# A decoder layer on one core: the order of all engines' calls and of SyncE's transfers, replaced by another order

## What was changed

No instruction is added, removed or altered. Only the lists are other: the table `USES` (which use of PSUM goes to which space, and in what order), the list of SP's DMAs, and the lists of TensorE, ScalarE, VectorE and GpSimd. SP's list begins (`+` added, `-` removed):

```diff
             load_wk()
             load_rope()
+            load_wq()
+            load_xT(1)
             load_other_xT()
-            load_xT(1)
-            load_wq()
             first_image_low(0, 1)
             first_image_high(0, 0)
             first_image_low(0, 0)
             load_first_k()
+            first_image_low(1, 1)
             load_q(0)
             first_image_high(1, 1)
-            first_image_low(1, 1)
             swap(2)
+            first_image_low(1, 0)
             first_image_high(1, 0)
-            first_image_low(1, 0)
             load_k(1)
             load_q(1)
             swap(3)
+            other_diag_heads()
             load_cross()
+            images_high(2)
+            images_low(2)
             load_ctxT()
             swap(4)
             load_x()
-            images_high(2)
-            images_low(2)
-            other_diag_heads()
+            images_low(3)
+            load_k(2)
             load_q(2)
-            load_k(2)
+            swap(5)
             images_high(3)
-            images_low(3)
+            swap(6)
             load_ffn()
-            swap(5)
+            images_high(4)
+            images_low(4)
             load_q(3)
             load_k(3)
...
             load_qx(1)
+            qx_image_low(2)
             images_low(7)
+            qx_image_high(2)
             images_high(7)
-            qx_image_high(2)
-            qx_image_low(2)
+            load_kx(2)
+            load_qx(2)
+            qx_image_high(3)
+            qx_image_low(3)
             load_q(7)
-            qx_image_high(3)
-            load_qx(2)
-            qx_image_low(3)
             load_k(7)
```

ScalarE's list begins:

```diff
+            load_first_xT()
             load_wv()
-            load_first_xT()
             warm_up()
             first_high(0, 1)
+            first_image_high_k()
             v_copy(1)
-            first_image_high_k()
+            v_copy(0)
             first_high(0, 0)
+            qk_copy(2)
+            first_high(1, 1)
+            v_copy(6)
+            load_other_first_k()
             v_copy(2)
```

```diff
             ffn_up(5, 0)
             pvx_transposes(7)
+            ffn_up(5, 1)
             x2_transposes(6)
-            ffn_up(5, 1)
             att2_transposes(7)
+            ffn_up(6, 1)
             dense(7)
-            ffn_up(6, 1)
             ffn_down(5)
             ffn_up(6, 0)
             x2_transposes(7)
+            ffn_down(6)
             ffn_up(7, 0)
-            ffn_down(6)
             ffn_up(7, 1)
             ffn_down(7)
```

More of the change, by code:

```diff
@@ L430, in _ @@
             load_x()
-            images_high(2)
-            images_low(2)
-            other_diag_heads()
+            images_low(3)
+            load_k(2)
             load_q(2)
-            load_k(2)
+            swap(5)
             images_high(3)
-            images_low(3)
+            swap(6)
             load_ffn()
-            swap(5)
+            images_high(4)
+            images_low(4)
             load_q(3)
             load_k(3)
-            images_high(4)
             kx_image()
-            images_low(4)
+            images_low(5)
             images_high(5)
-            swap(6)
+            qx_image_high(0)
+            swap(7)
+            qx_image_low(0)
             load_kx(0)
-            images_low(5)
-            qx_image_low(0)
-            qx_image_high(0)
             load_qx(0)
             load_q(4)
+            load_k(4)
+            load_kx(1)
+            images_low(6)
+            images_high(6)
+            qx_image_low(1)
+            qx_image_high(1)
+            load_q(5)
             other_kx_heads()
[L454 to L457, removed]
             load_k(5)
[L459 to L463, removed]
             load_q(6)
@@ L757, in _ @@
             first_proj(0, 0)
-            v_proj(0)
             v_proj(1)
             first_proj(1, 1)
+            v_proj(0)
+            qk_proj(2)
+            first_proj(1, 0)
+            v_proj(6)
+            qk_proj(4)
+            v_proj(3)
             v_proj(2)
+            v_proj(5)
+            qk_proj(5)
             qk_proj(3)
[L763 to L766, removed]
+            v_proj(7)
             qk_proj(6)
-            qk_proj(4)
@@ L769, in _ @@
-            v_proj(5)
-            v_proj(4)
-            v_proj(7)
+            max_scores(0, 1, 1)
             max_scores(0, 0, 0)
+            max_scores(0, 1, 0)
             max_scores(0, 0, 1)
[L774 to L778, removed]
             qk_proj(7)
             max_scores(0, 2, 1)
+            max_scores(0, 3, 0)
+            max_transposes(0, 0)
+            max_scores(0, 3, 1)
@@ L781, in _ @@
             exp_scores(0, 0, 0)
+            max_transposes(0, 1)
+            v_proj(4)
             max_scores(0, 2, 0)
             exp_scores(0, 0, 1)
-            max_scores(0, 3, 0)
+            exp_scores(0, 1, 1)
             max_scores(1, 2, 0)
-            max_transposes(0, 1)
             max_transposes(0, 2)
-            exp_scores(0, 1, 1)
             max_scores(1, 1, 0)
+            max_scores(1, 1, 1)
+            max_transposes(0, 3)
             exp_scores(0, 2, 0)
-            max_scores(1, 1, 1)
@@ L806, in _ @@
+            max_transposes(1, 2)
             max_transposes(1, 0)
             vx_proj(1)
+            exp_scores(1, 1, 0)
+            exp_scores(1, 0, 1)
+            max_scores(1, 3, 0)
             pv(0, 1)
+            exp_scores(1, 2, 1)
             max_scores(2, 1, 0)
-            max_transposes(1, 2)
-            exp_scores(1, 0, 1)
+            max_transposes(1, 3)
+            max_scores(2, 0, 1)
             exp_scores(1, 2, 0)
-            max_scores(2, 0, 1)
-            exp_scores(1, 2, 1)
+            exp_scores(1, 0, 0)
@@ L832, in _ @@
             max_scores(3, 2, 0)
+            max_transposes(2, 0)
+            qx_proj(0)
+            max_scores(3, 2, 1)
+            max_transposes(2, 3)
+            exp_scores(2, 0, 1)
             max_transposes(2, 2)
-            max_scores(3, 2, 1)
-            qx_proj(0)
-            exp_scores(2, 0, 1)
             max_scores(3, 0, 0)
+            max_transposes(2, 1)
+            max_scores(3, 3, 0)
             pv_transposes(1)
-            max_transposes(2, 3)
-            max_scores(3, 3, 0)
-            max_transposes(2, 1)
             exp_scores(2, 2, 1)
@@ L847, in _ @@
             max_scores(3, 1, 1)
+            exp_scores(2, 0, 0)
             max_transposes(3, 2)
-            exp_scores(2, 0, 0)
             max_transposes(3, 0)
@@ L854, in _ @@
             pv(2, 0)
+            exp_scores(3, 2, 0)
             max_scores(3, 3, 1)
             pv(2, 1)
-            exp_scores(3, 2, 0)
             maxx_scores(0, 1)
@@ L894, in _ @@
             exp_scores(4, 2, 0)
+            max_scores(5, 0, 0)
+            x1_transposes(2)
             max_transposes(4, 3)
-            max_scores(5, 0, 0)
             exp_scores(4, 1, 1)
@@ L1345, in _ @@
             exp(4, 2, 0)
+            x1T_copy(2)
             maxT(4, 3)
@@ L1677, in _ @@
             first_low(1, 0)
+            reduce(0, 1, 1)
             reduce(0, 0, 0)
@@ L1681, in _ @@
             split_max(0, 0)
-            reduce(0, 1, 1)
+            reduce(0, 3, 0)
+            split_max(0, 1)
             reduce(0, 3, 1)
@@ L1798, in _ @@
             reduce(7, 0, 0)
+            normalize2(0)
+            reduce(3, "x", 1)
             split_max(7, 0)
-            reduce(3, "x", 1)
             stats1(5)
             reduce(3, "x", 0)
+            normalize1(5)
             reduce(7, 1, 0)
             reduce(7, 2, 0)
-            normalize1(5)
+            split_maxx(3)
+            split_max(7, 1)
             attention2(1)
-            split_max(7, 1)
             reduce(7, 2, 1)
             split_max(7, 2)
-            split_maxx(3)
             reduce(7, 3, 0)
@@ L2000, in place_v @@
                     ).then_inc(v_placed[b % 2], 1)
+            clear_rows()
+            clear_v()
             clear_diag()
-            clear_qx()
-            clear_kx()
-            clear_rows()
-            rope_cosine(2)
-            rope_sine(2)
-            clear_v()
-            rope_sum(2)
-            rope_cosine(3)
-            place_v(1)
-            qk_high(2)
+            clear_kx()
+            rope_cosine(2)
+            place_v(0)
+            rope_sine(2)
+            rope_sum(2)
+            qk_high(2)
+            place_v(1)
+            rope_cosine(3)
+            qk_low(2)
+            clear_qx()
             rope_sine(3)
-            place_v(0)
-            qk_low(2)
             rope_sum(3)
```

492 lines of the change are left out of this document (238 added, 254 removed), and 43 rows, old and new, of the table USES.

## What the kernel has to compute

```python
x = _layernorm(x + attn(x, ...))          # q, k, v = x @ W + b; rotary on q and k; softmax; no output projection
x = _layernorm(x + xattn(x, ctx, mask))   # 16 heads over 64 context rows, additive mask * -1e9, dense projection
x = _layernorm(x + relu(x @ W1 + b1) @ W2 + b2)   # 128 -> 512 -> 128
```

## Baseline

| | |
|---|---|
| median of 3 runs | 246.56 us (246.34 to 247.43) |
| the profiled execution's own time | 245.99 us |
| its span, first to last instruction | 244.2 us |
| busy: PE / DVE / ACT / POOL | 219.4 / 180.7 / 158.1 / 98.7 us |
| share of the span | 90% / 74% / 65% / 40% |
| DMA | 28.08 MB, mean 115 GB/s |
| granted TensorE clock | 1.000 |

### Its profile

The page is one execution under the profiler, slowest core; times in us unless marked ns, Lnnn a source line. Parts: engine busy times, 40 slices in busy tenths (PEclk is TensorE's granted clock), DMA queues, the critical chain, the costliest instruction groups (busy, mean ns, idle before and its releaser), DMA issues.

```text
span 244.2 us, 5502 instructions
## 1 busy us (share of the span) xinstructions
PE 219.4 (90%) x1744; PEld 168.0 (69%) x1744; DVE 180.7 (74%) x387; ACT 158.1 (65%) x306; POOL 98.7 (40%) x131
## 2 busy tenths in 40 slices
PE   5998788899887989999999699999999999999881
PEld 3786455576565766675677496797977789988670
DVE  6466999689999799798997289763815866656553
ACT  2168687485288378796487589598983855656430
POOL 9804971928386405542004405101504551234341
PEclk9999999999999999999999999999999999999999
DMA  6167849583855520614702622030121324100011
GB/s 219 71 210 244 239 127 307 158 264 103 309 166 154 167 77 20 226 31 139 250 0 52 209 78 72 0 81 6 42 65 41 101 87 112 41 21 21 3 43 43
DMA packets 20460, 28.08 MB, mean 115 GB/s; under 512 B 5313, under 2 KB 16193, under 8 KB 20297
## 3 DMA queue, kind: packets, MB, share of 16 engines
q1 hardware_dynamic: 19800, 26.95, 35.7%
q10 hardware_dynamic: 632, 0.79, 1.1%
HBM read 14.72 MB, written 11.27 MB: 106 GB/s over the span
## 4 chain that ended last, share of the span: by engine, by line
PE 61%; DVE 19%; issue 9%; DMA 5%; ACT 1%; SPq 1%; POOL 0%; POOLq 0%; DVEq 0%; ACTq 0%
DVE neg_max L1490 11%; PE scores L579 8%; PE bank L596 8%; PE scores L558 7%; PE bank L751 4%; PE bank L740 4%; PE scores L679 3%; PE scores L655 3%; PE scores L658 3%; PE scores L680 3%; DVE max_parts L1499 2%; PE scores L596 2%; DMA wq_sb<-wq 2%; DMA q_rows<-z_self 2%; PE scores L740 2%
## 5 line engine op out<-in xcount | busy, mean ns | idle before, releaser
L1490 DVE TENSOR_REDUCE neg_max<-scores 128x4 f32<-128x1024 f32 x64 | 75.6, 1217 | 9.9 <-PE scores L558 9.1
L1166 ACT ACTIVATE probs<-scores 128x1024 f32<-128x1024 f32 x64 | 64.1, 1026 | 10.2 <-PE scores L579 9.4
L579 PE MATMUL scores<-q_rows,k_diag 128*128 128x256 f32 x256 | 43.5, 296 | 3.5 <-ACT ctxvT L1173 1.2
L558 PE MATMUL scores<-k_diag,q_rows 96*128 96x512 f32 x128 | 41.7, 420 | 4.6 <-DVE neg_max L1490 3.2
L579 PEld LDWEIGHTS scores<-q_rows,k_diag 128*128 128x128 f32 x256 | 34.9, 189 | 12.9 <-issue 7.3
L1490 DVE TENSOR_REDUCE neg_maxx<-scores 128x16 f32<-128x1024 f32 x16 | 19.5, 1222 | 13.5 <-PE scores L658 13.5
L558 PEld LDWEIGHTS scores<-k_diag,q_rows 96*128 96x128 f32 x128 | 19.9, 188 | 13.3 <-issue 11.1
L596 PE MATMUL bank<-probs,v_ones 128*32 128x256 f32 x416 | 25.1, 382 | 0.0
L1906 POOL TENSOR_SCALAR var_eps<-mean_var 128x2 f32<-128x2 f32 x24 | 5.3, 219 | 46.6 <-DVE mean_var L1520 46.6
L1915 POOL TENSOR_TENSOR sum<-att,xT_sb 128x256 f32<-128x256 f32 x8 | 5.8, 730 | 42.9 <-DVE att L1565 42.9
L1211 ACT ACTIVATE probsx<-scores 128x1024 f32<-128x1024 f32 x16 | 15.8, 1035 | 5.8 <-PE scores L680 5.8
(11 more groups left out here) (182 smaller groups left out, 432.1 us busy)
## 6 DMA issues: line engine op xcount, KB each, us to landing
z_self<-qk_parts SPq DMA_DIRECT2D x21, 256.0 KB, 3.7
q_rows<-z_self SPq DMA_DIRECT2D x8, 384.0 KB, 3.6
qx_slots<-z_qx SPq DMA_DIRECT2D x8, 384.0 KB, 3.6
k_diag<-z_self SPq DMA_DIRECT2D x30, 96.0 KB
z_qx<-qx_parts SPq DMA_DIRECT2D x8, 256.0 KB, 2.3
qk_swapped<-qk SPq DMA_DIRECT2D x12, 128.0 KB, 3.2
xT_sb<-x SPq DMA_DIRECT2D x1, 1024.0 KB, 6.2
z_qx<-qx_parts SPq DMA_DIRECT2D x8, 128.0 KB, 2.0
```

What stands on the lines that cost most here:

```text
L558: mm = pe.matmul(score(use, b)[:, h * S:(h + 2) * S], qr_r[0:NROWS, b % 2, g, t * P:(t + 1) * P], kd_r[0:NROWS, b % 2, h:h + 2, g, :], sta ...
L579: mm = pe.matmul(score(use, b)[:, (2 * j + kt) * S:(2 * j + kt + 1) * S], kd_r[:, b % 2, 2 * half + j, g, kt * P:(kt + 1) * P], qr_r[:, b ...
L1166: ins = nc.scalar.activation(probs[:, g, 2 * half:2 * half + 2, :, :], score(use, b), ACT.Exp, scale=KSCALE)
L1490: ins = nc.vector.tensor_reduce(out, score(use, b).rearrange("p (h k) -> p h k", k=SC if g == "x" else S), AX.X, ALU.max, negate=True)
```

## Forecast, written ahead of the run

TensorE was taken as the bound over most of the kernel, so only idle time and slow-paced early matmuls could gain. Terms: -1.4 - 1.2 - 1.9 - 0.8 + 1.6 = -3.7 us, median 242.9 us, range 240.2 to 246.4.

## On the chip

The kernel now needs 1.4% less time.

The changed kernel takes 245.22 us (median of 20 runs, 242.04 to 250.16), the kernel before on the same chips 247.80 (20 runs, 245.67 to 251.28). The ratio of the two is 0.9859 [0.9823, 0.9895], that is -3.5 us with an interval of -4.4 to -2.6. The two medians differ by 2.6 us. Forecast were -3.7 us and 242.9 as a median. The 246.56 of the first three runs stood on the low side of what the kernel before takes, so the absolute forecast is 2.3 us low while the difference is met.

What follows compares the result with a forecast made beforehand.

Steps and rivals of the forecast that it cites:

- term 2: Head-row copy of item 1 issued earlier: TensorE's wait before exp_scores at 44.94 us goes, -1.2 us (0 to -2.15).
- term 3: Item 2's cross slots: load_qx(2) ahead of load_q(7) removes TensorE's wait at 138.93 us, -1.9 us (0 to -1.9).
- Term 1: The start, up to the first score matmul: reordered loads and projections bring it earlier, -1.4 us (0 to -3.0).
- (a): At the start, item 0's x first on ScalarE's queue: k's projection starts at 4.1 instead of 5.49 us.
- (b): At the start, wq issued third instead of fifth: q's projection ends at 8.2 instead of 10.20 us.
- (d): At the start, first_high(0, 0) stands behind v_copy(0): cast between 10.3 and 12.0 us, 12.38 before; gain 0.4 to 2.1.
- (e): At the start, load_q(0) stands behind first_image_low(1, 1), counted against the gain: goes out at about 14.4 instead of 15.95 us.
- Term 4: Waits for normalize1(0) at 62.89 us (-0.5) and at the end around ffn_up(7, 0) (-0.3): together -0.8 us.
- Term 5: New small waits after 20.84 us from calls that change places: +1.6 us (-1 to +5).
- The blocked SyncE queue: Rival: item 2's loads wait behind images_low(3) for GpSimd's qk_low(3); slower, 248.5 us; chance 0.09.
- The absorbed case: Rival: the start's gain is lost in the VectorE-bound 21 to 90 us or to new waits; 246.3 us; chance 0.13.
- the half case: Rival: gains at 44 and 138 us come but the start gives nothing; -2.3 us, 244.3; chance 0.20.

Runs made afterwards that it cites:

- number 6: Kernel before with only the first seven loads ordered as in the changed kernel (wq third, item 0's x first on ScalarE's queue): 244.66 us, ratio 0.9867.
- number 9: number 7 with first_image_low(1, 1) put ahead of load_q(0), as the changed kernel has it: 244.78 us, ratio 0.9849 against the kernel before.
- number 3: Kernel before with only the head-row copy (other_diag_heads) moved right behind swap(3): 248.70 us, ratio 1.0027.
- number 5: Kernel before with only load_x moved behind item 2's images and the head-row copy: 248.43 us, ratio 1.0001.
- Numbers 4: Kernel before with only load_qx(2), the cross slots of item 2, moved ahead of load_q(7): 247.31 us, ratio 0.9961.
- number 7: Kernel before with first seven loads reordered, load_x behind item 2's images and load_qx(2) ahead of load_q(7): 241.48 us, ratio 0.9752.
- Number 2: Changed kernel with five filling matmuls, products unused, ahead of the wait for q's rows: 245.37 us, ratio 0.9884 against the kernel before.
- Number 12: number 7 with the head-row copy right behind swap(3): 241.30 us, ratio 0.9689 against the kernel before.
- number 11: number 7 without the move of load_x: 242.99 us, ratio 0.9766 against the kernel before.

## Looking back

### Why the prediction came out right, step by step

The difference is the forecast one, -3.5 against -3.7 us. The terms that make it up are not, so that the sum is so close is in good part luck: term 2 gave nothing where 1.2 us were counted, term 3 half of what was counted, and the other moves came to nothing net where 1.6 were set aside.

**Term 1** (-1.4). (a) and (b) were right: k's projection at 3.99 (said 4.1), q's projection done at 6.54 + 0.59 = 7.1 (said 8.2), because the higher pace came at 5.0 already; wq landed at 1.64 + 4.3 = 5.9 (said 5.7). (c) came at 7.72 (8.2), (d) at 9.19 (10.3 to 12.0), (e) at 13.14 (14.4), and the first score at 18.83 (19.4). What was mis-sized is the worth of the load order with (d) and (e) absent: -3.3 us (number 6). (e) was named and its sign was right, but it was priced only as lateness. It costs +2.4 us (number 9) although q's rows are just 0.84 us and the first score 0.34 us later; in the profiles the loss comes between 27 and 43 us. So the start in the changed kernel is near -3.3 + 2.4 = -0.9, with some 2.3 us of uncertainty, so that the forecast -1.4 is neither shown nor refuted, and the bound of -3.0 "if q's load follows its images directly" was what the load order alone gives.

**Term 2** (-1.2). The mechanism was right, the head copy held b 1's `exp_scores`; the value is 0 within 1 us (numbers 3 and 5). The failed step is taking TensorE's idle time of 1.19 us for time of the kernel. In number 3 the wait that "I count nothing" had left out, the one for item 2's rows behind the same late images, comes next; in number 5 neither wait is there and the time is still the same. What takes the time up there no run shows. "Would end at about 39" for item 0's last `exp_scores` was wrong too: in the profile after they end at 43.6, after stretches at the lower pace, and item 2's loads go out behind it at 43.64 and 47.05, no earlier than before.

**Term 3** (-1.9): the wait went. Measured alone it is -1.0, with -1.9 at the interval's edge; where the rest goes is not shown.

**Term 4** (-0.8): 0.46 us less at 62.80, as taken. At the end nothing: 0.98 us remain ahead of the last `ffn_down`, the 0.46 ahead of `ffn_up(7, 0)` is gone, and 0.77 at 233.57, ahead of `x2_transposes(7)`, has come.

**Term 5** (+1.6): new waits did come, 2.28 us at 69.37 and 0.99 at 121.20. They are more than the 3 us between 50 and 140 us that the prediction gave as a sign of being wrong, but as others closed, the idle time of that stretch is 7.0 us against 7.4. By time, the changed kernel (0.9859, 0.9842) equals number 9 (0.9849), which has only the loads, the image, x and the slots: all the other moves together, the head rows and `normalize1(0)` among them, net to about 0, with some 1.5 us of uncertainty. Numbers 4 and 6 add up to -4.3 us where number 7 has -6.1; the excess of 1.8 lies inside the sum of their intervals.

**The clock.** "The rise should come earlier" was right: pairs took 0.69 us from 5.01 on instead of 11.70. That the same change makes a new idle stretch, and that the clock then falls, was not foreseen: the paragraph on the clock looked only at what brings the rise. Over 20 runs of the changed kernel the mean granted clock is 0.968, over 29 of the one before 0.983, and within the changed kernel's runs a lower clock goes with a longer time (correlation -0.85, 2.06 us for 0.01). That is a correlation: a run with longer waits has both. Number 2 shows that keeping the clock up at 18 us buys nothing. Number 12's profile has a later first score than number 9's and is faster, so the lateness of the first score alone is not what number 9 pays. The mean granted clock of number 9's six runs is 0.966 to 0.974, that of number 11's, on the same chip, 0.979 to 1.000.

**Rivals.** The blocked SyncE queue did not occur: GpSimd's low part for item 3 was done at 35.76 (34.5 expected), the image went out at 35.86, and item 0's last `exp_scores` ended later than that (43.6). The absorbed case at 246.3 falls with the ratio's interval; the half case (-2.3 us) lies just outside it, and close to the 2.6 us between the medians, so it is not clearly excluded.

Open: how the 2.4 us of number 9 split between VectorE's stretched instructions and the clock, how one image issued earlier brings them about, and why starts of otherwise equal lists differ from run to run (wq took 5.4 us to land in one profile of the old load order, 6.8 in another, with first scores at 20.84 and 23.27).

### What to carry to other kernels

Order the first loads by first use over both issuing queues, and keep everything else off the queue ahead of the row load that ends the start: here moving three loads gave what several hundred moves did, and one issue ahead of that load took some 2.4 us back. Where a wait has one late transfer behind it, list every load behind that transfer, and do not take the wait for time of the kernel before it is measured: here both waits behind the x load could go and nothing was gained. Run the few edits one can name by themselves, because a whole new order hides good and bad ones in one number.

### What the runs showed of the hardware

The granted clock fell to the lower level after TensorE had idled 2.16 us (16.67 to 18.83), 1.89 us (number 9), and 2.28 us at 69 us. It stayed at 1.00 over 1.00 and 1.25 us (numbers 6 and 7) and over the 1.19 us at 44.94 before. It also stayed up in before's 138.93 after 1.89 us. And it fell where there was no such gap: in number 6 it reads 0.71 from 28 to 32 us and 0.50 from 32 to 36, and no gap between the first score and 30 us is longer than 0.69 us. So the length of one gap alone does not decide.

A VectorE instruction on 128x8 elements (line 1502) takes 0.17 us while GpSimd is idle (163.01 us in the profile after) and up to 1.2 us beside GpSimd's. VectorE's timeline, then GpSimd's of the same time:

```profile
65.31 1.20 DVE L1502 TENSOR_TENSOR max_parts<-neg_max,max_parts 128x8 fp32r<-128x8 f32 x1
...
67.99 0.64 DVE L1502 TENSOR_TENSOR max_parts<-neg_max,max_parts 128x8 fp32r<-128x8 f32 x1
```

```profile
65.21 1.28 POOL L1988 TENSOR_TENSOR qk_parts<-qk_rope,qk_parts 128x512 fp32r<-128x512 f32 x1
...
67.89 0.72 POOL L1936 TENSOR_TENSOR qx_parts<-qx,qx_parts 128x256 fp32r<-128x256 f32 x1
```

Both last until the GpSimd instruction beside them ends (66.51 and 66.49, 68.63 and 68.61). VectorE's next ones in line are what TensorE awaits at 69.37. The kernel before has the same at other times (1.19 us at 35.20, beside a GpSimd instruction that ends 0.02 earlier), so a plan that counts 0.17 us for this instruction can be 1 us off where GpSimd works. The Trainium skill, "SBUF — State Buffer", section "Who interferes with whom", states that a VectorE instruction with two SBUF inputs contends with a GpSimd instruction that reads SBUF; by that rule, the trace agrees, for line 1502 has two inputs and ends with its neighbour. The cast ahead of it, with one input, is stretched as well: 1.19 us at 27.55 in number 9, where 0.16 is usual, and it ends at 28.74 beside a GpSimd product that ends at 28.71.
